# A two-layer block: GpSimd's scaling of attention values held back to the first maximum of the pair two further on

## What was changed

Before a pair's four multiplications, for pairs 0 to 5 of a batch, GpSimd waits for one more semaphore: the count that VectorE raises with each maximum, at the value that the first maximum of the pair two further on gives it. Pairs 6 and 7 are as before.

```diff
                 for p in range(AP):
                     pool.wait_ge(a["bc"], ONE + 32 * (AP * b + p + 1))
+                    if p < AP - 2:
+
+                        pool.wait_ge(a["max"], ONE + 2 * TB * (AP * b + p + 2) + 1)
                     for part in range(4):
                         cols = slice(part * GW // 2, (part + 1) * GW // 2)
                         if part % 2 == 0:
```

## The computation

```python
q = jnp.einsum('qdh,bcd->bhcq', Q, x) * sq
k = jnp.einsum('qdh,bcd->bhcq', K, x) * sq
v = jnp.einsum('vdh,bcd->bhcv', V, x) * sv
att = jnp.einsum('bhcq,bhCq->bhcC', q, k) / d_query
att = jnp.where(causal, att, -jnp.inf)
p = jax.nn.softmax(att, axis=-1)
y = jnp.einsum('bhcC,bhCv->bhcv', p, v)
z = jnp.einsum('dvh,bhcv->bcd', W, y) * (math.sqrt(d_embed / d_value) / num_heads)
```

## Where the time went without the edit

| what | value |
|---|---|
| time, median of 3 | 2098.35 us (2097.64 to 2100.14) |
| profiled execution, its own time | 2096.96 us |
| its span | 2095.2 us |
| TensorE matmul busy | 1838.8 us (88%) |
| VectorE busy | 1295.7 us (62%) |
| ScalarE busy | 1067.1 us (51%) |
| GpSimd busy | 293.6 us (14%) |
| GpSimd scaling, L798 | 128 instructions, 96.0 us |
| mean granted TensorE clock | 0.947 |

### One profiled run, no edit

How to read it: one execution, slowest core, us unless ns; L and a number is a source line. 1 busy time by engine, 2 the same in 40 slices (tenths; PEclk the granted TensorE clock), 3 DMA queues, 4 the chain that set the end, 5 groups by cost and what they waited for, 6 DMA issues and landing times.

```text
span 2095.2 us, 42191 instructions
## 1 busy us (share of the span) xinstructions
PE 1838.8 (88%) x13137; PEld 1109.9 (53%) x13137; DVE 1295.7 (62%) x3135; ACT 1067.1 (51%) x2212; POOL 293.6 (14%) x347
## 2 busy tenths in 40 slices
PE   6888742899999899999999999899999999999954
PEld 3555421122222466666666666666666666666643
DVE  5777698234334455555767767467667656776756
ACT  2333211788878455555455555256555535555511
POOL 3444422100000001010201001110010020100120
PEclk9999865899999999999999999999999999999977
DMA  3000079889985101011001001000010100100100
GB/s 109 1 0 0 5 118 159 108 97 112 112 102 60 33 15 28 14 28 25 5 18 26 14 15 29 27 15 15 15 28 14 26 15 15 29 14 14 29 21 10
DMA packets 79138, 79.68 MB, mean 38 GB/s; under 512 B 5928, under 2 KB 59692, under 8 KB 78877
## 3 DMA queue, kind: packets, MB, share of 16 engines
q1 hardware_dynamic: 79005, 78.09, 23.3%
HBM read 70.06 MB, written 7.60 MB: 37 GB/s over the span
## 4 chain that ended last, share of the span: by engine, by line
PE 70%; issue 12%; DVE 9%; ACT 3%; POOL 2%; DMA 2%; DVEq 1%; SPq 1%; ACTq 0%; POOLq 0%; PEldq 0%
PE banks L1368 15%; PE banks L1406 14%; PE banks L1384 13%; PE banks L1235 5%; PE banks L1325 5%; PE banks L1244 5%; PE banks L1328 3%; PE banks L1520 3%; ACT arena L931 2%; DMA parts_dram<-arena 1%; PE banks L1267 1%; DVE arena L553 1%; PE banks L1479 1%; POOL arena L774 1%; DVE arena L533 1%
## 5 line engine op out<-in xcount | busy, mean ns | idle before, releaser
L1780 DVE CUSTOM_DVE_ANT_0 arena<-banks,mod_rows 128x640 f32<-128x640 f32 (+7 forms) x512 | 369.7, 756 | 209.9 <-PE banks L1368 164.2
L973 ACT ACTIVATE arena<-arena 128x640 f32<-128x640 f32 (+7 forms) x512 | 392.4, 770 | 118.3 <-DVE arena L1780 115.9
L1368 PE MATMUL banks<-arena 64*128 64x512 f32 (+3 forms) x1536 | 346.3, 518 | 45.9 <-DVE arena L553 24.3
L1406 PE MATMUL banks<-const,arena 128*128 128x128 f32 x2304 | 363.7, 285 | 2.0 <-ACT arena L973 0.9
L531 ACT ACTIVATE arena<-banks 128x512 f32<-128x512 f32 (+3 forms) x384 | 174.4, 489 | 337.3 <-PE banks L1406 337.3
L1406 PEld LDWEIGHTS banks<-const,arena 128*128 128x128 f32 x2304 | 245.9, 141 | 159.3 <-issue 136.4
L1384 PE MATMUL banks<-arena 128*64 128x128 f32 x4608 | 309.1, 279 | 4.0 <-DVE arena L533 3.8
L931 ACT ACTIVATE arena<-banks 128x1024 f32<-128x1024 f32 x256 | 248.1, 1021 | 53.9 <-PE banks L1235 50.6
L1384 PEld LDWEIGHTS banks<-arena 128*64 128x64 f32 x4608 | 247.5, 137 | 45.9 <-issue 43.5
L533 DVE COPY arena<-banks 128x512 f32<-128x512 f32 (+3 forms) x384 | 202.0, 554 | 98.8 <-PE banks L1406 95.9
L1368 PEld LDWEIGHTS banks<-arena 64*128 64x128 f32 x1536 | 156.8, 186 | 183.0 <-issue 130.5
(11 more groups left out here) (189 smaller groups left out, 2023.7 us busy)
## 6 DMA issues: line engine op xcount, KB each, us to landing
arena<-wT_dram SPq DMA_DIRECT2D x128, 256.0 KB, 18.2
mod_rows<-inv_dram SPq DMA_DIRECT2D x64, 256.0 KB, 4.1
arena<-in_qkv SPq DMA_DIRECT2D x34, 192.0 KB, 4.0
arena<-parts_dram SPq DMA_DIRECT2D x48, 128.0 KB, 5.5
parts_dram<-arena SPq DMA_DIRECT2D x8, 384.0 KB, 8.7
x<-in_x SPq DMA_DIRECT2D x4, 512.0 KB, 8.8
wT_dram<-arena SPq DMA_DIRECT2D x8, 256.0 KB, 4.7
arena<-in_r_const SPq DMA_DIRECT2D x1, 1536.0 KB, 6.5
```

The source lines that it names most:

```text
L973: act.activation(row, row, ACT.Exp, bias=neg_max[:, u:u + 1], scale=-1.0, accum_out=denom[:, parity, u:u + 1]).then_inc(a["exp"], 1)
L1368: last = pe.matmul(bank(2 * hh + at // GW)[:, 0:w], q_pair[head, parity, i * P:(i + 1) * P], k_pair[head, parity, at:at + w], start=True, ...
L1406: last = pe.transpose(bank(turn_bank(i, hh, q))[:, kk % GT * P:(kk % GT + 1) * P], probs[:, 2 * (i % 2) + hh, kk * P:(kk + 1) * P], ident)
L1780: dve.tensor_tensor_reduce(out=probs[:, 2 * (step % 2) + hh, 0:w], in0=banks[:, 2 * hh:2 * hh + 2, :].rearrange("p n t -> p (n t)")[:, 0:w ...
```

## Forecast, written ahead of the run

TensorE was taken to set the pace; 9 to 18 pairs times 0.34 us gave 3.1 to 6.1 us, taken as 4.8 us with register work, so 2093.5 us, range 2089 to 2098.

## On the chip

Run time went down by 0.69%.

| kernel | median | runs | ratio to before, 95% interval |
|---|---|---|---|
| before | 2098.11 us | 5 (2095.67 to 2100.14) | |
| with the change | 2082.66 us | 5 (2081.35 to 2086.73) | 0.9931 (0.9919 to 0.9942) |

The kernel became 0.69% faster, by that ratio about 14.5 us (12.2 to 17.0). The forecast had the right direction and a third of the size: 4.6 to 4.8 us, with a range that ended at 2089 us.

What follows compares the result with a forecast made beforehand.

Steps and rivals of the forecast that it cites:

- this mechanism: Second layer's attention, step 5 of the next pair: GpSimd's multiplications stretch quantiser operations, 0.97 us instead of 0.52, 0.75 instead of 0.34.
- The price of one step: Step 5 of the next pair: stretched quantiser operations delay the step's maxima by 0.86 us.
- TensorE can win back only its idle time, not the 0.86 us: Second layer's attention, 18 pairs with quantiser work: TensorE regains only its wait for a maximum, 0.34 us in perhaps half.
- The chain of waits: Second layer's attention: it was said to run almost wholly through TensorE's matmuls, with 0.01 us there in the following pair.
- The new place: Start of a pair: only small maxima, PSUM copies and one short reciprocal on VectorE, little that GpSimd can hurt.
- The feared 0.3 us in 24 pairs: Start of a pair: multiplications stretch first maxima and turned copies, about 7 us, giving 2101 us; chance of slower 0.05.

## Afterwards

### Why the prediction was right in kind and wrong in size

**Main cause, shown.** The gain is three VectorE operations of the quantiser (128x352, SBUF to SBUF, in step 4 of pairs 1 to 6 of batches 1 to 3) that no longer wait behind GpSimd's multiplications. They took 34.45 us in 18 pairs before and 21.55 after: 12.9 us. With GpSimd's multiplications of the moved pairs left out and everything else as before, the kernel took 0.9935 of its time, and with the change 0.9931. With only half of them moved, so that the other half mostly ended before the quantiser began, it took 0.9924. The forecast named this mechanism, and these operations.

**The price of one step, nearly right.** The forecast read 0.86 us of delay in one pair. Over the 18 pairs it is 12.9 / 18, 0.72 us. It spoke of step 5 as the place; the operations that are held up close step 4, just ahead of step 5's first maximum, which changes nothing in its sum.

**The step that failed: "TensorE can win back only its idle time, not the 0.86 us".** From that the forecast took 0.34 us a pair, saw 0.01 us of idle in the next pair, and let perhaps half the pairs gain: 3.1 to 6.1 us. In fact all 18 pairs gained, 0.3 to 1.2 us each, apart from one with 2.27 us, of which 1.6 us is clock. Their sum is 14.3 us and without that 12.7 us, against 12.9 us that the operations lost. In the very pair with 0.01 us of idle the length went from 38.99 to 38.43 us, while its three operations lost 0.54 us.

The wait was there, but under the name of TensorE's work. Here is TensorE's timeline in that step, before (scores of step 6, both heads in one entry), and then after:

```profile
1266.96 2.65 PE L1368 MATMUL banks<-arena 64*128 64x512 f32 x8
```

```profile
1263.67 2.19 PE L1371 MATMUL banks<-arena 64*128 64x512 f32 x8
```

Eight matmuls of the same shapes took 2.65 us and then 2.19, both at a granted clock of 1.00. Each head's scores wait for that head's maximum of the step before, and the wait of the second head lies inside the entry. The weight loads' row shows it: in the waits of 1040 to 2000 us, TensorE's loads for the scores waited for the maxima 33.1 us in 87 cases before and 22.8 us in 51 after. Before, then after (who waited for whom, us, times, longest):

```profile
PEld banks L1368 <- DVE arena L1780: 33.1, 87, 4.2
PE banks L1368 <- DVE arena L1780: 12.4, 18, 2.7
```

```profile
PEld banks L1371 <- DVE arena L1783: 22.8, 51, 4.3
PE banks L1371 <- DVE arena L1783: 9.8, 9, 2.8
```

On the page the scores' busy time fell from 346.3 to 337.9 us with the same 1536 matmuls, 8.4 us, and the idle time before them only from 45.9 to 42.7, 3.2 us. The mean of one matmul stayed 518 ns: on the average none became shorter, they stand closer together. The forecast had looked at the smaller part. The chain of waits had the same flaw: it put 2.65 us down to seven of these matmuls, where the step before, a little narrower, shows 1.50 us for eight.

```profile
1263.03 1.50 PE banks L1368 x8
...
1266.96 2.65 PE banks L1368 x7
```

In this step VectorE came last: before the change the first maximum of step 5 began 0.36 us after the quantiser's last operation (1265.94 us), while the scores had been there since 1264.53. That a delay of VectorE there passes on is shown by adding to its work: one more operation of 0.52 us in the changed kernel raised the ratio from 0.9931 to 0.9992, about 12.8 us for 24 operations, a part of which may be clock. In the 18 pairs, where the clock was full, it came to 8.0 us: twelve passed the whole delay on, and six won back a part or all of it. So some pairs can make up for some of such a delay, but for far less than the forecast took it to be.

**The new place costs nothing that can be measured, as forecast.** The kernel without the multiplications was no faster than the one with them at the new place (0.9935, 0.9918 to 0.9951, and 0.9931, 0.9919 to 0.9942). Copies out of PSUM beside GpSimd kept 0.69 us and the maxima theirs. The feared 0.3 us in 24 pairs did not appear.

**What the two engines share.** The Trainium skill, page "SBUF — State Buffer", section "Who interferes with whom", says that a VectorE instruction in a two-port mode, or with two SBUF inputs against a GpSimd one that reads SBUF, shares a port pair with GpSimd, and that "Whoever issues first gets the shared pair for the whole instruction; the other **fully blocks**". This case's traces agree. With GpSimd's start moved onto the quantiser, the operation with two SBUF inputs (L472) took 0.52 us when it began 0.01 us ahead of GpSimd's piece, which then took 1.09 instead of 0.73 us, and 1.08 us when it began 0.03 us behind. The two with a single SBUF input (L474, L475) took 0.75 instead of 0.34 us; in which mode they ran, no run here shows. The waits are some 0.14 us shorter than what the other had left to run by its undisturbed duration (0.56 of 0.70 us, 0.36 of 0.51), so as recorded the two overlap by that much. Operations that read PSUM were not touched (copy of 128x512 at 0.69 us, maximum of 128x640 at 0.82).

### What to carry to other kernels

When GpSimd's work can wait, put it beside VectorE work that reads PSUM, not beside VectorE work from SBUF to SBUF; half of it moved is enough where the other half doesn't meet such work. Compare the duration of the same VectorE operation with and without GpSimd beside it before judging an idle engine harmless. And before saying that a delay is hidden because another engine shows no idle time, compare that engine's entries with equal ones elsewhere: a run of eight matmuls in 2.65 us that takes 2.19 in another pass holds a wait of 0.46 us.

### What was not expected of the hardware

A few hundredths of a microsecond between two starts decide which engine pays: 0.56 us for VectorE where GpSimd was 0.03 us ahead, 0.36 us for GpSimd where VectorE was 0.01 us ahead. So the cost of such an overlap varies from pair to pair (the quantiser's three operations took between 1.61 and 2.38 us before, and 1.20 us without GpSimd), and setting GpSimd right on the quantiser cost only 4.7 us more in the 18 pairs than the old place, less than the 7 to 12 us expected.
